# Where PE turns the output of two attention groups: ahead of the third exponential matmul or behind the values

## The edit

In the second quarter of each even period from the third on, `transpose_o` and its two waits now stand ahead of the third exponential matmul and no longer behind the values. The waits are the same, and so is the order of the programs of the other engines.

```diff
                     for_max(0)
                     exp_scores(g, j, 1)
                     for_max(1)
+                    if j == 1 and g > 0 and g % 2 == 0:
+                        n = slot_no_of["out", g // 2 - 1]
+                        pe.wait_ge(o_saved, g // 2)
+                        pe.wait_ge(slot_taken, n - 1)
+                        transpose_o(max_pair[n % 2][:, 0, :]).then_inc(slot_filled, 1)
                     exp_scores(g, j, 2)
                     if j > 0:
                         values(g, j - 1)
                     elif g > 0:
                         values(g - 1, TB - 1)
-                    if j == 1 and g > 0 and g % 2 == 0:
-                        n = slot_no_of["out", g // 2 - 1]
-                        pe.wait_ge(o_saved, g // 2)
-                        pe.wait_ge(slot_taken, n - 1)
-                        transpose_o(max_pair[n % 2][:, 0, :]).then_inc(slot_filled, 1)
                     if j == 1 and g + 1 < NG:
                         turn_shift(g + 1)
                     exp_scores(g, j, 3)
```

## The program it belongs to

```python
h = _layernorm(x) * (1 + ca) + sa
Q, K = _rope(Q, K)                       # of h @ Wq.T + bq, h @ Wk.T + bk
scores = einsum('bhqd,bhkd->bhqk', Q, K) / sqrt(HD)
w = softmax(scores, axis=-1)
attn = einsum('bhqk,bhkd->bhqd', w, V)
x = x + ga * (out @ Wo.T + bo)           # out: the heads of attn, side by side
h = _layernorm(x) * (1 + cb) + sb
x = x + gb * experts(h)                  # top-1 gate, 8 experts, gelu
```

## The kernel as it stood

| | |
|---|---|
| time, median of 3 runs | 328.62 us (328.26 to 330.14) |
| the profiled execution: its time, its span | 328.26 us, 326.5 us |
| mean granted TensorE clock | 0.974 |
| PE busy | 303.2 us, 93% |
| DVE busy | 229.2 us, 70% |
| ACT busy | 165.5 us, 51% |
| chain that ended last, by engine | PE 82%, DVE 12%, ACT 2%, issue 2% |
| the four transposes of an output (line 1147) | x28, 81.1 to 213.1 us, 272 to 329 ns each |

### Profiler output for the unedited kernel

The page is one execution under the profiler, slowest core; times in us unless marked ns, Lnnn a source line. Parts: engine busy times, 40 slices in busy tenths (PEclk is TensorE's granted clock), DMA queues, the critical chain, the costliest instruction groups (busy, mean ns, idle before and its releaser), DMA issues.

```text
span 326.5 us, 4736 instructions
## 1 busy us (share of the span) xinstructions
PE 303.2 (93%) x1743; PEld 160.0 (49%) x1743; DVE 229.2 (70%) x369; ACT 165.5 (51%) x320; POOL 98.1 (30%) x100
## 2 busy tenths in 40 slices
PE   7689887999999999999999999999987799999991
PEld 4342343333334334334343343345455599999990
DVE  6845889899999989999999899724657513223321
ACT  1013314678777887887878878874510022111110
POOL 6470769438995000000000000000005743222231
PEclk9799997899999999999999999999997999999997
DMA  7707625676445743354335422401204159000100
GB/s 225 270 11 231 189 68 149 242 259 183 141 129 185 217 145 81 135 179 139 93 129 179 142 82 89 132 2 47 84 0 162 58 143 318 30 31 32 32 29 27
DMA packets 25408, 40.95 MB, mean 125 GB/s; under 512 B 3429, under 2 KB 17029, under 8 KB 25258
## 3 DMA queue, kind: packets, MB, share of 16 engines
q1 hardware_dynamic: 23098, 33.70, 32.8%
q0 software_dynamic: 2288, 6.96, 6.6%
HBM read 30.28 MB, written 10.53 MB: 125 GB/s over the span
## 4 chain that ended last, share of the span: by engine, by line
PE 82%; DVE 12%; issue 2%; ACT 2%; POOL 1%; POOLq 0%; DVEq 0%; ACTq 0%
PE bank L1114 20%; PE bank L1140 18%; PE max_pair L1103 10%; PE max_pair L1365 9%; PE bank L1380 8%; DVE sb_negmax L774 5%; PE bank L1026 2%; PE max_pair L1161 1%; PE bank L1326 1%; DVE sb_probs L720 1%; PE bank L1034 1%; PE max_pair L1188 1%; PE max_pair L1147 1%; PE max_pair L997 1%; PE bank L1042 1%
## 5 line engine op out<-in xcount | busy, mean ns | idle before, releaser
L774 DVE TENSOR_REDUCE sb_negmax<-max_pair 128x2 f32<-128x1024 f32 x128 | 150.5, 1219 | 14.7 <-PE max_pair L1103 14.6
L648 ACT ACTIVATE sb_probs<-bank 128x512 f32<-128x512 f32 x256 | 134.0, 604 | 37.0 <-PE bank L1114 36.6
L1114 PE MATMUL bank<-sb_qx,sb_kx 64*128 64x512 f32 x256 | 88.6, 473 | 0.9 <-ACT sb_probs L648 0.9
L1114 PEld LDWEIGHTS bank<-sb_qx,sb_kx 64*128 64x128 f32 x256 | 36.0, 187 | 69.6 <-ACT sb_probs L648 62.4
L1140 PE MATMUL bank<-sb_probs,sb_vx 128*18 128x512 f32 x512 | 68.3, 605 | 0.5
L1103 PE MATMUL max_pair<-sb_kx,sb_qx 62*128 62x512 f32 x256 | 57.1, 437 | 2.7 <-DVE sb_negmax L774 2.6
L525 POOL TENSOR_TENSOR sb_rstd<-sb_rstd,sb_minus_half 128x4 f32<-128x4 f32 x2 | 2.1, 1028 | 142.1 <-DVE sb_rstd L715 142.1
L1103 PEld LDWEIGHTS max_pair<-sb_kx,sb_qx 62*128 62x128 f32 x256 | 25.1, 188 | 16.8 <-DVE sb_negmax L774 9.9
L676 ACT ACTIVATE sb_late<-max_pair 128x512 f32<-128x512 f32 x16 | 9.6, 597 | 41.1 <-PE max_pair L1365 41.1
L1365 PE MATMUL max_pair<-sb_attn,sb_experts 128*128 128x128 f32 x256 | 29.8, 275 | 0.6 <-DVE sb_attn L951 0.6
L1365 PEld LDWEIGHTS max_pair<-sb_attn,sb_experts 128*128 128x128 f32 x256 | 29.5, 192 | 1.0 <-issue 0.7
(11 more groups left out here) (169 smaller groups left out, 276.3 us busy)
## 6 DMA issues: line engine op xcount, KB each, us to landing
sb_experts<-w_in SPq DMA_DIRECT2D x16, 1024.0 KB, 5.5
sb_qx<-qx_scratch SPq DMA_DIRECT2D x32, 128.0 KB, 2.3
sb_kx<-kx_scratch SPq DMA_DIRECT2D x32, 64.0 KB, 2.1
qx_scratch<-sb_experts POOLq DMA_DIRECT2D x3, 512.0 KB, 5.1
routed_scratch<-sb_experts POOLq DMA_DIRECT2D x1, 1040.0 KB, 6.8
sb_probs<-routed_scratch SPq DMA_DIRECT2D x8, 130.0 KB, 2.5
sb_x<-x_in SPq DMA_DIRECT2D x2, 512.0 KB, 4.7
sb_experts<-wmod_in SPq DMA_DIRECT2D x1, 1024.0 KB, 8.1
```

Source lines behind the costliest of these rows:

```text
L648: nc.scalar.activation(probs[:, j % 2, i, :], exp_bank[n % 3][:], ACT.Exp, scale=SCALE).then_inc(tile_taken, 1)
L774: nc.vector.tensor_reduce(negmax[:, g % 2, :, i, j], max_pair[n % 2][:], AX_X, ALU.max, negate=True).then_inc(slot_taken, 1)
L1114: nc.tensor.matmul(exp_bank[n % 3][:], kx[rows_h, g % SLOTS, j * P:(j + 1) * P].bitcast(F32R), qx[rows_h, g % SLOTS, i // HALVES, :].bitca ...
```

## Forecast, written ahead of the run

The prediction took PE together with ACT to set the pace where the change acts. Seven times 0.92 us is 6.4 us, added to 328.6 us gives 335.0 us, range 332.4 to 336.6.

## Timing with the edit

The edit cost 2.2% of the run time.

The changed kernel took 336.91 us (median of 4, 334.02 to 338.54) beside 328.81 us for the kernel before: a ratio of 1.0222, 95% interval 1.0177 to 1.0267. A second set of runs gave 336.15 us and 1.0207 (1.0164 to 1.0251). The prediction was 335.0 us, 332.4 to 336.6. The ratio times the 328.62 us of before is 335.9 us, inside that range; the median itself lies 0.3 us above it.

What follows compares the result with a forecast made beforehand.

Steps and rivals of the forecast that it cites:

- PE with ACT paces this stage, and DVE does not: Seven even periods between 81 and 213 us: PE sets the pace together with ACT; DVE runs close behind.
- The strongest counter-case: DVE is the true limit; earlier output takes about 0.5 us from its queue each time, about 325.5 us; faster given 0.04.
- The sum per place, 0.92 us: At each occurrence the fourth exponential matmul comes at about 127.25 against 126.33, 0.92 us later on the path.
- half of the 2.35: Two reductions start at 123.72 and take 2.35 us, so the first, which the transposes need, ends at about 124.90.
- nothing is won back in the next quarters: Next quarters follow the fourth matmul by a fixed 2.6 us; PE has little idle time to win the loss back.
- all seven places cost the same: Each of the seven even periods loses 0.92 us, seven times 0.92 being 6.4 us.

## Afterwards

### Why the kernel became slower, and how the prediction stood

**The main cause.** The moved transposes stand at seven places, one in each even period from the third on, and write a pair of banks that DVE is still reducing. Behind the values that pair had been free for 0.6 us; in front of the third exponential matmul PE must stand still until the reduction ends, 1.04 us at the five middle places, and that matmul and all that follows it in the loop come late. A quarter with the transposes took 4.43 us instead of 3.43. With that wait alone put in front of the matmul, and the transposes left where they were, it took 4.26 us: 0.83 of the 1.0 us come from the wait without the moved work. Over the stage in which the change acts this made 5.9 us at full clock, of the 7.3 to 8.1 us by which the medians of two sets of runs differ.

**That PE with ACT paces this stage, and DVE does not: right.** The strongest counter-case was a gain, to about 325.5 us, from taking the output earlier out of DVE's queue (its own seven times 0.5 us would give 325.1). DVE did get free earlier and then waited more for PE's maxima, 16.0 us instead of 7.4 between the first place and the last. Nothing of it reached the end.

**The sum per place, 0.92 us: right to 0.08 for the five middle ones.** They cost 1.0 us each. From the end of the reduction to the transposes 0.14 us passed, where 0.05 was reckoned, and the reduction itself takes 1.22 us, not half of the 2.35 that the row shows for two, as the two overlap in the record. That nothing is won back in the next quarters held there too: each again took 2.6 us.

**That all seven places cost the same: wrong, in both directions.** At the seventh the row maxima are through, so no reduction stands in that quarter. There PE waited 0.93 us for ACT's copy of the output bank, some of it time in which it would have idled anyway, and the place cost 0.44 us. The prediction had overlooked this second wait, for it lay under the first at the other places; put in front of the matmul by itself it cost 0.31 to 0.34 us a place.

**The first place cost more.** Ahead of its reduction DVE casts the row maxima, and while GpSimd works on the modulation this cast took 0.57 and 0.82 us in the two traces of the change, against 0.17 at the later places. Before the change it took 0.81 too, and the quarter still ended after 3.54 us, since nothing on the path waited for DVE. In the change PE stood still for 1.44 and 1.69 us. In one trace the place then took 4.82 us at full clock, which is the 4.43 of the middle places and the 0.40 by which the cast was longer. In the other the granted clock was 0.53 over the following 3.6 us, close to the lower of the two levels (1.2 of 2.4 GHz), and the place took 6.59, where by the cast alone it would have taken about 5.1 (an estimate: 4.43 and 0.65). With the cast and the subtraction behind it moved behind the reduction it took 4.33 us. In the trace with the cast of 0.82 us, the cast ended 0.04 us after a GpSimd instruction that had begun before it. The Trainium skill (SBUF — State Buffer, section "SBUF: two separate sides") says that DVE, in a performance mode with two ports, and GpSimd lock one pair of ports against each other, which the one that starts first holds for its whole instruction while the other blocks; by that rule the cast, if it ran in such a mode, which no run here shows, had to outlast the GpSimd instruction, and the trace agrees, 80.60 us against 80.56.

**The sum over the stage.** In the second trace of the change, at full clock, the seven places come to 1.28 us at the first, five times 1.0 and 0.44, or 6.7 us, and the prediction had 6.4. Some 0.8 us came back in two quarters behind the first place, 2.6 us instead of 2.81 and 2.59 instead of 3.22. The second of these came in the trace of before behind a subtraction of DVE that took 1.28 us beside GpSimd, and in this trace of the change behind one of 0.18 us; in the other traces that quarter took 3.18 and 3.21 us where one instruction of this split took 1.24 and 1.29, and 2.59 to 2.78 where it took 0.17 to 0.83. Why the first of the two became shorter stays open. That leaves 5.9 us in the stage (156.89 against 151.03). That 5.9 lies so near 6.4 is in part luck: the places cost 0.3 us more than reckoned in all, the first and the last of them missing in opposite directions, and the 0.8 us that came back were not in the prediction.

**What is not in the sum.** The spans of the two traces compared here, of before and of the second trace of the change, differ by 9.9 us (336.4 and 326.5). Besides the 5.9, 0.7 lie ahead of the stretch of 156.89 us, 1.6 at the end of the attention and 1.8 around the first picks of the experts, the last two with a lower granted clock in this trace of the change (0.94 and 0.72) where the trace of before has full clock. The work of these stages is the same in both kernels. The first trace of the change has the drop at the picks (0.72) and not the one at the end of the attention, and kernels of this study with other placements show one of the two and not the other. Executions with the same mean granted clock compare better: one of the change at 0.976 took 334.02 us, and two of the kernel before, at 0.975 and 0.976, took 327.69 and 328.74, 5.3 to 6.3 us less, as the stage has it. Whether the change makes such drops more frequent stays open, and so does the rest, 1.4 to 2.2 us, of the difference of the medians: the mean clocks of eight executions of the change (0.955 to 0.976) and of fourteen of the kernel before (0.951 to 0.976) overlap.

### What to carry to other kernels

Before moving an instruction up in an engine's program, follow each semaphore that it waits on to the producer's time in the trace: a wait that was long fulfilled at the old place may be the last to end at the new one, and it then holds back everything queued behind it. A buffer that comes from a rotation is free only when the reader of its last use is through, so an earlier place can need another buffer, not just another line. Where a move passes several waits, look for those that the longest one hides, and check whether the first and the last repetition of the loop have the same neighbours as the middle ones.

### What the runs showed of the hardware

A standstill of PE of 1.69 us was followed by 3.6 us at a granted clock of 0.53, while standstills of 1.44 us (in a second trace of the changed kernel) and 1.37 us (with the wait for the reduction alone put ahead of the third matmul) at the same place were followed by full clock. And the clock fell at the end of the attention too, where PE was nearly always busy: busy times by stretch (PE, PEld, DVE, ACT, POOL, each with its count; granted clock, DMA share, GB/s) in that second trace of the changed kernel, then in the kernel before.

```profile
220.10:246.90 26.80, 26.36 (x141) 12.56 (x141) 11.04 (x25) 14.39 (x28) 1.04 (x1) 0.94 0.12 40
```
```profile
213.50:238.70 25.20, 24.76 (x142) 12.29 (x142) 11.88 (x28) 14.39 (x28) 1.04 (x1) 1.00 0.13 43
```

The same stretch of work took 26.8 and 25.2 us. So one trace of a kernel with such stages can lie some 1.6 us from the next with the clock alone as the visible difference, and a place is better judged by its own quarter than by the span.
